# Moving the edge correction of a 3x3 convolution into its 64-row section as half-height matmuls

### What is the reference?

```python
y = ln2d(x, ln1_w, ln1_b)
y = pw(y, pw1_w, pw1_b)          # 64 -> 128 channels, with a bias
y = dwconv3(y, dw_w, dw_b)       # 3x3, zero padding ("SAME")
y = simple_gate(y)               # x1 * x2
...
x = x + beta1 * y
...
return x + beta2 * y2
```

### What was edited?

The edge correction of both blocks of a pair is issued inside the low-weight section, after its fifth tap (`CORR_AT = 4`): two matmuls of 64 rows, one for each half of the array, in place of one of 128 rows ahead of each block's nine high-weight matmuls. Their number stays 512, and that of the top and bottom rows stays 32. Each 64-row half now holds a full set of the three pieces, on its rows 0, 8 and 32 (absolute rows 0, 8, 32 and 64, 72, 96), so GpSimd prepares a mask and more copies, and VectorE forms the pieces with two multiply-adds over all rows.

```diff
--- before.py
+++ after.py
@@ -160,8 +160,10 @@
         corr_o = prep_only("p (a b) -> p (a b)", a=1, b=P)
         corr = sb("corr", [P, P])
         corr_part = sb("corr_part", [P, P], BF16)
+        part_mask = sb("part_mask", [P, 2])
         edge_cols = sb("edge_cols", [P, BLOCK_ROWS, 2], BF16)
         edge_top = sb("edge_top", [P, W], BF16)
+        is_third = sb("is_third", [P, W], BF16)
         edge_bottom = sb("edge_bottom", [P, W], BF16)
         wbd2 = sb("wbd2", [P, P])
         wbd2_b = sb("wbd2_b", [P, P])
@@ -365,6 +367,7 @@
         X_BANKS = (bank[0], bank[7])
         Z_BANKS = (bank[1], bank[2], bank[5], bank[6])
         CONV_BANKS = (bank[0], bank[1], bank[2], bank[7])
+        CORR_AT = 4
         spare = bank[5]
         norm_bank = bank[3]
 
@@ -593,9 +596,17 @@
                                              ALU.mult, ALU.mult))
                 prep(nc.gpsimd.tensor_scalar(corr_o[:, 4 + 2 * k:6 + 2 * k], taps[:, 2 * k, 0:3:2], col_o[:, 1:2],
                                              None, ALU.mult))
-            for at in (32, 64):
+            for at in (8, 32, 64, 72, 96):
 
                 prep(nc.gpsimd.tensor_copy(corr_o[:, at:at + 8], corr_o[:, 0:8]))
+
+            prep(nc.gpsimd.memset(part_mask[:, 0:1], 1.0))
+            prep(nc.gpsimd.memset(part_mask[:, 1:2], 0.0))
+            for at in (0, 64):
+                for k in range(2):
+                    prep(nc.gpsimd.tensor_scalar(part_mask[at:at + 32, k:k + 1], part_of[at:at + 32, 0:1], 8.0, None,
+                                                 ALU.is_ge))
+            prep(nc.gpsimd.tensor_scalar(part_mask[:, :], part_mask[:, :], -1.0, None, ALU.mult))
             prep(nc.gpsimd.tensor_tensor(colsum[:, 6:7], lines[:, 0, 0:1], lines[:, 0, 1:2], ALU.add))
             prep(nc.gpsimd.tensor_tensor(colsum[:, 6:7], colsum[:, 6:7], lines[:, 0, 2:3], ALU.add))
             prep(nc.gpsimd.tensor_scalar(col_o[:, 2:3], colsum[:, 6:7], col_o[:, 1:2], col_o[:, 0:1],
@@ -632,17 +643,21 @@
             by_rank(pool, separable, general)
 
             def where(dst, n):
-                return nc.gpsimd.tensor_scalar(dst, part_of[:, 0:1] if dst.shape[-1] == 1 else part_of[:, :],
-                                               float(n), None, ALU.is_equal)
-            prep(where(edge_top[:, :], 0))
-            prep(where(edge_bottom[:, :], 1))
+
+                wide = dst.shape[-1]
+                prep(nc.gpsimd.tensor_scalar(dst, part_of[:, 0:wide], float(n), None, ALU.is_equal))
+                prep(nc.gpsimd.tensor_scalar(is_third[:, 0:wide], part_of[:, 0:wide], float(n + 8), None,
+                                             ALU.is_equal))
+                prep(nc.gpsimd.tensor_tensor(dst, dst, is_third[:, 0:wide], ALU.add))
+            where(edge_top[:, :], 0)
+            where(edge_bottom[:, :], 1)
             for dst, corners in ((edge_top, (4, 5)), (edge_bottom, (6, 7))):
                 for at, n in zip((0, W - 1), corners):
-                    prep(where(colsum[:, 7:8], n))
+                    where(colsum[:, 7:8], n)
                     prep(nc.gpsimd.tensor_tensor(dst[:, at:at + 1], dst[:, at:at + 1], colsum[:, 7:8], ALU.add))
             for r in range(BLOCK_ROWS):
                 for s in range(2):
-                    prep(where(edge_cols[:, r, s:s + 1], 2 + s))
+                    where(edge_cols[:, r, s:s + 1], 2 + s)
             pool.memset(split[:, :, :, 0:W + 2:W + 1].bitcast(F32), 0.0).then_inc(pads_zeroed, 1)
 
             def split_lo(b, c, piece):
@@ -860,6 +875,21 @@
             by_rank(pe, separable, general)
 
 
+            def correct(i):
+
+                for half in range(2):
+                    lanes = slice(C * half, C * half + C)
+                    acc = CONV_BANKS[(i + half) % 4]
+                    nc.tensor.matmul(acc[:, :].rearrange("p (r w) -> p r w", w=W)[:, :, 0:W:W - 1],
+                                     corr_part[lanes, :], edge_cols[lanes, :, :], start=False, stop=False,
+                                     skip_group_check=True)
+                if i == 0:
+                    nc.tensor.matmul(CONV_BANKS[0][:, 0:W], corr_part[0:C, :], edge_top[0:C, :], start=False,
+                                     stop=False, skip_group_check=True)
+                if i == SLOTS - 2:
+                    nc.tensor.matmul(CONV_BANKS[(i + 1) % 4][:, N - W:N], corr_part[C:P, :], edge_bottom[C:P, :],
+                                     start=False, stop=False, skip_group_check=True)
+
             def conv_block(b, i, between):
                 c, j = i // BLOCKS, i % BLOCKS
                 slot, q, n = c % 2, b * CHUNKS + c, b * SLOTS + i
@@ -880,18 +910,10 @@
                             nc.tensor.matmul(CONV_BANKS[(i + half) % 4][:, :], w_lo[lanes, t, :],
                                              window(lanes, half, t), start=(t == 0), stop=False,
                                              skip_group_check=True)
+                        if t == CORR_AT:
+                            correct(i)
+                acc = CONV_BANKS[i % 4]
                 between()
-                acc = CONV_BANKS[i % 4]
-
-                nc.tensor.matmul(acc[:, :].rearrange("p (r w) -> p r w", w=W)[:, :, 0:W:W - 1],
-                                 corr_part[:, :], edge_cols[:, :, :], start=False, stop=False,
-                                 skip_group_check=True)
-                if i == 0:
-                    nc.tensor.matmul(acc[:, 0:W], corr_part[:, :], edge_top[:, :], start=False,
-                                     stop=False, skip_group_check=True)
-                if i == SLOTS - 1:
-                    nc.tensor.matmul(acc[:, N - W:N], corr_part[:, :], edge_bottom[:, :],
-                                     start=False, stop=False, skip_group_check=True)
                 for t in range(9):
 
                     mm = nc.tensor.matmul(acc[:, :], w_hi[:, t, :], window(slice(0, P), i % 2, t), start=False,
@@ -1250,13 +1272,12 @@
                 if n == 4:
                     prep(nc.vector.tensor_copy(corr[:, :], mats[:, P:2 * P]))
                     prep(nc.vector.tensor_copy(corr_part[:, :], corr[:, :]))
-                    for first in (32, 64):
-
-                        for at in range(first, 96, 32):
-                            lanes = slice(at, at + 32)
-                            prep(nc.vector.tensor_tensor(corr[lanes, :], corr[lanes, :], corr_part[lanes, :],
-                                                         ALU.subtract))
-                            prep(nc.vector.tensor_copy(corr_part[lanes, :], corr[lanes, :]))
+
+                    for k in range(2):
+                        prep(nc.vector.scalar_tensor_tensor(out=corr[:, :], in0=corr_part[:, :],
+                                                            scalar=part_mask[:, k:k + 1], in1=corr[:, :],
+                                                            op0=ALU.mult, op1=ALU.add))
+                        prep(nc.vector.tensor_copy(corr_part[:, :], corr[:, :]))
                 if n == 5:
                     for s in range(2):
                         lanes, own = slice(64 * s, 64 * s + 64), slice(64 * s, 64 * s + 64)
```

### Where does the old version spend its time?

The page is one execution under the profiler, slowest core; times in us unless marked ns, Lnnn a source line. Parts: engine busy times, 40 slices in busy tenths (PEclk is TensorE's granted clock), DMA queues, the critical chain, the costliest instruction groups (busy, mean ns, idle before and its releaser), DMA issues.

```text
span 4084.7 us, 130023 instructions
## 1 busy us (share of the span) xinstructions
PE 4007.9 (98%) x49346; PEld 3121.2 (76%) x49346; DVE 2582.0 (63%) x4571; ACT 2290.3 (56%) x3561; POOL 1410.4 (35%) x1104
## 2 busy tenths in 40 slices
PE   7999999999999999999999999999999999999996
PEld 7999999999999997666666666666666666666662
DVE  7566666666666666566666666666666666665666
ACT  4777777777777774354454454454454454454453
POOL 3111111111111113344454454454454454454442
PEclk9999999999999999999999999999999999999998
DMA  2354445544545445744644644644644544544532
GB/s 66 87 139 131 131 132 132 132 131 131 132 132 131 131 132 138 162 109 95 146 108 94 145 108 94 145 108 95 144 108 97 143 109 98 140 110 98 139 95 64
DMA packets 366562, 486.49 MB, mean 119 GB/s; under 512 B 30304, under 2 KB 292704, under 8 KB 341856
## 3 DMA queue, kind: packets, MB, share of 16 engines
q1 hardware_dynamic: 363504, 484.86, 48.0%
q10 hardware_dynamic: 2928, 0.24, 0.0%
HBM read 350.78 MB, written 134.22 MB: 119 GB/s over the span
## 4 chain that ended last, share of the span: by engine, by line
PE 93%; DVE 3%; ACT 2%; issue 1%; POOL 0%; DMA 0%; DVEq 0%; ACTq 0%; SPq 0%; POOLq 0%
PE bank L897 25%; PE bank L707 19%; PE bank L880 13%; PE bank L699 13%; PE bank L934 6%; PE bank L692 6%; PE bank L916 5%; PE bank L925 5%; PE bank L886 1%; ACT rawc L1017 1%; DVE gate L1521 1%; ACT t_gate L1104 1%; DVE w_rows_b L1568 0%; DVE gate L1214 0%; ACT t_gate L1131 0%
## 5 line engine op out<-in xcount | busy, mean ns | idle before, releaser
L897 PE MATMUL bank<-split,w_hi 128*128 128x512 f32 x4608 | 1210.7, 408 | 0.0
L658 POOL TENSOR_TENSOR split<-rawc,split 64x640 fp32r<-64x640 f32 (+1 forms) x512 | 785.1, 1533 | 792.2 <-DVE split L1413 752.7
L897 PEld LDWEIGHTS bank<-split,w_hi 128*128 128x128 f32 x4608 | 835.0, 190 | 189.8 <-issue 19.5
L1280 DVE TENSOR_TENSOR gate<-gate,bank 128x512 f32<-128x512 f32 x1024 | 634.6, 681 | 497.8 <-ACT gate L1040 497.5
L1104 ACT ACTIVATE t_gate<-bank,col_o 64x512 f32<-64x512 f32 x512 | 350.7, 685 | 1029.1 <-PE bank L897 1025.3
L1492 DVE SCALAR_TENSOR_TENSOR gate<-bank,col_o,t_gate 64x512 f32<-64x512 f32 x512 | 379.4, 743 | 756.0 <-ACT t_gate L1104 714.0
L707 PE MATMUL bank<-t_out,gate 128*64 128x67 f32 x24576 | 799.0, 223 | 2.2 <-ACT gate L1049 2.2
L707 PEld LDWEIGHTS bank<-t_out,gate 128*64 128x64 f32 x24576 | 763.0, 136 | 35.4 <-issue 1.5
L699 PE MATMUL bank<-t_out,res 64*128 64x134 f32 x8192 | 772.5, 278 | 1.2 <-DVE gate L1280 1.2
L699 PEld LDWEIGHTS bank<-t_out,res 64*128 64x128 f32 x8192 | 722.0, 187 | 19.1 <-issue 1.3
L613 POOL TENSOR_TENSOR res<-res,rawc 128x512 f32<-128x512 f32 x256 | 268.6, 1049 | 1252.5 <-PE bank L692 1244.0
(11 more groups left out here) (149 smaller groups left out, 2993.6 us busy)
## 6 DMA issues: line engine op xcount, KB each, us to landing
rawc<-l_out SPq DMA_DIRECT2D x192, 576.0 KB, 7.3
res<-in_x SPq DMA_DIRECT2D x256, 256.0 KB, 3.1
l_out<-res SPq DMA_DIRECT2D x256, 256.0 KB, 2.3
stage<-l_out SPq DMA_DIRECT2D x512, 128.0 KB, 3.0
res<-l_out SPq DMA_DIRECT2D x128, 512.0 KB, 6.9
out_y<-t_out SPq DMA_DIRECT2D x256, 256.0 KB, 3.4
rawc<-l_out SPq DMA_DIRECT2D x64, 544.0 KB, 6.3
stage<-in_L_conv_pw_w ACTq DMA_DIRECT2D x4, 32.0 KB, 3.7
```

The costliest lines, as they stand in the source:

```text
L658: pool.tensor_tensor(low, rawc[lanes, slot, half * HALF_ROWS + lo:half * HALF_ROWS + hi, :], low, ALU.subtract).then_inc(split_done, 1)
L897: mm = nc.tensor.matmul(acc[:, :], w_hi[:, t, :], window(slice(0, P), i % 2, t), start=False, stop=(t == 8), skip_group_check=True)
L1280: nc.vector.tensor_tensor(zc, zc, Z_BANKS[2 * i + c][:, :], ALU.max).then_inc(z_ready, 1)
```

### How fast was the old version?

| | |
|---|---|
| time, median of 3 | 4085.89 us (4085.59 to 4085.91) |
| the profiled execution, its time and its span | 4086.53 us, 4084.7 us |
| TensorE (PE) matmuls, busy | 4007.9 us, 98% of the span |
| VectorE, ScalarE, GpSimd (POOL) busy | 63%, 56%, 35% |
| PE's share of the chain that ended last | 93% |
| high-weight matmuls, line 897 | 4608, 1210.7 us busy |
| low-weight matmuls, line 880 | 4608, 603.8 us busy |
| edge matmuls, line 886 | 512, median record 183 ns |
| mean granted clock of TensorE | 0.995 |

### What happened to the run time?

Change in run time: +0.3%.

The changed kernel takes 4097.7 us (median of 8, 4096.3 to 4099.9) where the kernel before takes 4085.6 us beside it: a ratio of 1.003, 95% interval 1.0021 to 1.004. The profiled execution has a span of 4097.1 us; that of before was 4084.7 us.

A forecast was written before the change was run, and what follows sets the result against it. The prediction took TensorE, busy for 98% of the span, to bound the kernel where the change acts. 26 us saved less 19 us added gave 7 us saved: 4079 us, between 4056 and 4099 us.

The forecast's parts named there:

- The saving: Ahead of each of 512 blocks: removing one 128-row edge matmul saves 0.05 us each, 26 us in all.
- The turn stays: Ahead of the high-weight matmuls: the 0.12 us is mostly the 64-row to 128-row turn, which they then make themselves.
- The pair in the low-weight section: Between two low-weight taps: each of 256 added 64-row pairs costs 0.075 us, at most 0.114 us; 19 us added.
- The added set-up of GpSimd is off the path: Set-up: GpSimd's added work costs nothing, as it idled 20.78 us before its first low split and VectorE bounds the start.
- The strongest way to the other side: Edge matmuls: exposed high-weight load leaves 0.02 us saved each (10 us), pairs cost 0.114 us (29 us), giving 4105 us.

### Why was the prediction wrong?

The main cause: the edge matmuls were moved from places where most of them cost almost nothing to a place where each pair costs its full price. With all edge matmuls left out, the loop over the blocks takes 2376.9 us. With the 512 of the kernel before, mostly at the turn from 64-row to 128-row work, it takes 2399.3 us, 22.4 us more; with the 256 pairs behind the fifth low-weight tap 2408.1 us, 31.2 us more. With the pairs kept as they are, 64 rows each, but put behind the ninth tap, right ahead of that turn, it takes 2384.0 us, and the kernel 4075.1 us instead of 4097.7 us.

The forecast was 4079 us: 26 us saved, 19 us added, nothing for the set-up. Against that the pairs cost 12 us more, the saving was 3 us smaller and the later start took 4 us, which together is the 19 us between the forecast and the measured time. The direction was wrong: faster had been given 0.43 and slower 0.23. The price of the pair alone turns 7 us saved into 5 us lost.

Point by point:

- *The saving, 0.05 us for each of 512 edge matmuls, 26 us in all: right in size.* The loops with and without them give 0.044 us and 22.4 us. The mean hides two prices, though, so that the size came out right by the mix of places. At a turn from 64-row to 128-row matmuls, some 360 of the 512, leaving out the edge moved the start of the third matmul behind it only from 0.918 to 0.897 us; where 128-row matmuls stood on both sides, from 1.012 to 0.904 us.
- *The turn stays and makes up most of the 0.12 us that the chain of waits charged for an edge matmul: right.* The edge and the nine high-weight matmuls took 2.34 us in the chain, and the nine alone take 2.31 us. The chain's price for a short instruction was not what came back when it went.
- *The pair in the low-weight section, 0.075 us, with 0.114 us as an upper bound: this is the term that failed.* It measured 0.122 us by the difference of the loops with and without the pairs (0.128 us by the distances of starts), so 31 us were added instead of 19 us. The prediction named a mechanism that fits the runs, the next tap's weight load that a matmul of 8 columns can't hide, and then priced it below the row it had: the first layer's pairs of 64-row matmuls with 134 columns, 16 matmuls in 0.91 us, 0.114 us a pair. It assumed that 8 columns must be cheaper than 134. They are not: with 256 columns in the pair the loop took 2405.6 us, and with 8 columns of the same type 2403.7 us. What costs is a hole of some 0.11 us behind a short matmul, and columns only fill it. The 0.114 us was no upper bound but about the price itself.
- *The added set-up of GpSimd is off the path, for it sat idle for 20.78 us and VectorE bounds the start: wrong for the part ahead of the first layer.* The idle 20.78 us belong to GpSimd's later work, at the end of the first layer; that work grew, the idle time fell to 11.66 us, and it did stay hidden. VectorE did bound the start of the kernel before, as the prediction read it; the slack that GpSimd had there was never sized. The added copies and the mask stand ahead of the signal for which TensorE waits at the start. That wait grew from 2.53 to 9.02 us, GpSimd became what the start hangs on, the first layer started 4.7 us later and the loop 3.8 us later. With the set-up ahead of the first layer alone added to the kernel before, the first layer started 5.0 us later and the loop 2.6 us later, while the time rose by 1.5 us, within its interval; so the delay is seen in the traces, and its share in the measured time is not settled.
- *The strongest way to the other side, 10 us saved (0.02 us each) and 29 us added (0.114 us a pair), 4105 us:* its price of a pair was nearly right; its saving was too small by half, for 0.02 us holds only at the turns.

That the hole is the weight load is the reading that fits all runs, not one that a record shows directly, and no run had a short matmul without a load of its own. It is as long for a 128-row edge in the middle of the high-weight matmuls (0.12 us, loop 2434.5 us) as for a pair of 64 rows (0.13 us); it hardly depends on the type (0.105 us with the taps' own type, 0.122 us with bf16), nor on the columns up to 256 (0.112 us); and it is all but gone at the turn (0.02 to 0.03 us). The trace has the load of the tap behind the pair start at the same time as the pair's own, here the timeline of PE's weight loads in the changed kernel, around one pair (start us, us):

```profile
3013.28 0.09 PEld L883 LDWEIGHTS bank<-edge_cols,corr_part 64*128 64x128 bf16 x1 [0.27 <-issue]
3013.28 0.20 PEld L910 LDWEIGHTS bank<-split,w_lo 64*128 64x128 f32 x1
3013.29 0.09 PEld L883 LDWEIGHTS bank<-edge_cols,corr_part 64*128 64x128 bf16 x1
3013.29 0.20 PEld L910 LDWEIGHTS bank<-split,w_lo 64*128 64x128 f32 x1
```

These loads begin as the pair begins, at 3013.28 us, and not under the fifth tap's 512 columns, whose matmuls began at 3013.05 us. The time is not lost right behind the pair, by the records, but one tap later: the next tap starts 0.04 us after the pair, and the one after it 0.32 us after that instead of 0.24 us. Nor is a load's record the time that is lost: the records are 0.09 and 0.20 us long, the hole is 0.11 to 0.13 us, and 256 columns, 0.12 us of distance, already fill it. The Trainium skill ("TensorE: Matmul & The Clock Gate", section "LDWEIGHTS (loading the stationary operand)") has a load take the number of its columns divided by 1.2, in ns, whatever its rows: for 128 columns an estimate of 107 ns by that page. The measured hole of 0.105 to 0.128 us, alike for 64 and 128 rows, agrees with that estimate; the records of the single loads, 0.09 and 0.20 us, do not show it.

### What carries over to other kernels?

Here a short matmul between long ones cost 0.11 to 0.13 us, however few its columns, by the reading above one weight load; it was nearly free (0.02 to 0.03 us) only at a turn from half-height to full-height matmuls, where by the same reading a load is unhidden anyway. So put small corrections at such turns, or give them columns that do useful work, and price a move by the distance of starts over the next two or three large matmuls, at each kind of place separately. And look for added set-up ahead of the first signal that the bounding engine waits for, not only at idle time elsewhere.

### What did the runs show of the hardware?

- The price of a short matmul by place: 0.02 to 0.03 us at a turn from 64-row to 128-row work, 0.11 to 0.13 us between matmuls of the same height, the same for one of 128 rows and for two of 64 rows side by side.
- The turn itself, without any edge: from the last low-weight matmul to the third high-weight one 0.897 us, 0.19 us more than three pitches of 0.236 us. The Trainium skill ("TensorEngine Tiling (Array Packing)", section "Key Properties") says that a change of tiling mode drains TensorE; the trace agrees that the turn costs time; how much of the 0.19 us is the drain and how much the unhidden load, no run here tells apart.
- A third bf16 matmul of 128 columns right behind such a pair (the top row of an image) moved the third tap behind it only from 0.824 to 0.832 us, counted from the start of the fifth tap.
